# Q projection of the second half of the tokens: inside the attention loop, or as blocks after it; and one Newton pass less

### Which function is being tuned?

```
x = x + ga * attn(layernorm(x) * (1 + ca) + sa)
x = x + gb * ffn (layernorm(x) * (1 + cb) + sb)

def attn(h):
    q = h @ Wq.T + bq;  k = h @ Wk.T + bk;  v = h @ Wv.T + bv
    q = q * cos + rotate_half(q) * sin          # k the same
    def feats(x):
        n = sqrt(sum(x * x, -1))
        p = (x / max(n, 1e-6)) @ R.T
        return concat([sin(p), cos(p)], -1) / sqrt(F)
    kv  = einsum('bhsf,bhsd->bsfd', feats(k), v)   # per token, over heads
    out = einsum('bhsf,bsfd->bhsd', feats(q), kv)
    return out @ Wo.T + bo
```

### What was edited?

The Q products of `sh=1` leave the loop and become two blocks after it, made like all others: ScalarE copies the product from PSUM to bf16, and VectorE rotates the copy. Their weights, loaded ahead of the loop before, are issued after it in program order. All blocks use one function again, in which the load of a block's bias row takes the next of all eight lanes, not one of lanes 4 to 7. `emit_rsqrt` makes one Newton pass, not two; it serves the feature norm and the layer norm of `sh=1`.

```diff
@@ emit_rsqrt
-            for _ in range(2):
+            for _ in range(1):
@@
-        def emit_qkv_wdma(sh, ob):
+        def emit_qkv_block(sh, ob):
             wname, wbi = wsrc[ob]
             wkey = f"awblk{ob % 2}"
             sch.dma("gpsimd", ... dram[wname][wbi]), lanes=(4, 5, 6, 7), ...
             sch.dma("gpsimd", lambda g, bsrc=bsrc, ob=ob, brow=brow: g.dma_start(
                 brow, dram[bsrc][0:1, (ob % 2) * 512:(ob % 2) * 512 + 512]),
-                lanes=(4, 5, 6, 7), writes=[brkey])
-
-        def emit_qkv_chunk(sh, ob, t, direct=False):
...
+                writes=[brkey])
+            for t in range(8):
...
-                    if direct:
-                        srbk = pk
-                        srb3 = pv.rearrange("p (h d) -> p h d", h=4)
-                    else:
-                        srb_ = srb if t % 2 == 0 else amsb[0:128, 14592:15104]
...
+                    srb_ = srb if t % 2 == 0 else amsb[0:128, 14592:15104]
+                    sch.op("scalar", lambda s, pv=pv, srb_=srb_: s.copy(srb_[:], pv),
+                           reads=[pk], writes=W(ar_ms, srbk, srb_lo, srb_lo + 1024))
...
@@ the loop of sh=0
-        emit_qkv_wdma(1, 0)
-        emit_qkv_wdma(1, 1)
         for t in range(8):
             if t:
                 emit_mid_B(0, t - 1)
...
             emit_ln1_tile(1, t, True, None, lnxsA, ... vr=True)
-            if t:
-                emit_qkv_chunk(1, 0, t - 1, direct=True)
-                emit_qkv_chunk(1, 1, t - 1, direct=True)
         emit_mid_B(0, 7)
-        emit_qkv_chunk(1, 0, 7, direct=True)
-        emit_qkv_chunk(1, 1, 7, direct=True)
-        emit_qkv_wdma(1, 2)
-        emit_qkv_wdma(1, 3)
-        for t in range(8):
-            emit_qkv_chunk(1, 2, t)
...
+        for ob in range(6):
+            emit_qkv_block(1, ob)
```

More of the change, by code:

```diff
@@ L595, in emit_qkv_wdma @@
                 writes=W(ar_aw, wkey, (ob % 2) * 16384, (ob % 2 + 1) * 16384))
+            isq, isv = ob < 2, ob >= 4
             bsrc = ["bq", "bq", "bk", "bk", "bv", "bv"][ob]
@@ L629, in emit_qkv_chunk @@
                 else:
-                    if direct:
-                        srbk = pk
-                        srb3 = pv.rearrange("p (h d) -> p h d", h=4)
-                    else:
-                        srb_ = srb if t % 2 == 0 else amsb[0:128, 14592:15104]
[L635 to L639, removed]
+                    srb_ = srb if t % 2 == 0 else amsb[0:128, 14592:15104]
+                    srbk = "srb" + ("A" if t % 2 == 0 else "B")
+                    srb_lo = 19968 if t % 2 == 0 else 29184
+                    sch.op("scalar", lambda s, pv=pv, srb_=srb_: s.copy(srb_[:], pv),
+                           reads=[pk], writes=W(ar_ms, srbk, srb_lo, srb_lo + 1024))
                     dstbuf = qr_t(t) if isq else kr_t(t)
@@ L643, in emit_qkv_chunk @@
                     hoff = (ob % 2) * 512
+                    srb3 = srb_[:].rearrange("p (h d) -> p h d", h=4)
                     dst3 = dstbuf[:, hoff:hoff + 512].rearrange("p (h d) -> p h d", h=4)
@@ L666, in emit_qkv_chunk @@
                         writes=[dkey])
-        def emit_qkv_block(sh, ob):
-            emit_qkv_wdma(sh, ob)
-            for t in range(8):
-                emit_qkv_chunk(sh, ob, t)
         def emit_mid_A(sh, t):
```

### Where does the old version spend its time?

One profiled execution on the slowest core, in us unless ns is written; L12 is line 12 of the kernel. 1 busy time (PEld: TensorE's weight loads), 2 busy tenths in 40 slices (PEclk: granted clock), 3 DMA queues, 4 the chain that ended last, 5 costly groups with the idle time before them and its releaser, 6 DMA issues.

```text
span 3945.0 us, 32192 instructions; the slowest of 8 cores (3896.8 to 3945.0 us)
## 1 busy us (share of the span) xinstructions
PE 2536.2 (64%) x10824; PEld 1089.5 (28%) x10824; DVE 1355.4 (34%) x2504; ACT 370.1 (9%) x406; POOL 170.7 (4%) x294
## 2 busy tenths in 40 slices
PE   3359622232394333395379768995899579986886
PEld 1124211111131111132134323442344234432332
DVE  0466255545442455445622112221222022221203
ACT  0111211211111110201200000000000000000000
POOL 0000000000000011000000000000000000000000
PEclk8569855555697655696589879997899889997998
DMA  9514400000133553720054575339643864448548
GB/s 164 110 43 67 75 15 15 15 23 15 18 70 67 91 100 66 156 66 1 1 102 72 110 224 158 70 71 233 203 89 60 163 242 107 91 75 245 160 80 272
DMA packets 84939, 395.09 MB, mean 100 GB/s; under 512 B 7184, under 2 KB 7440, under 8 KB 75312
## 3 DMA queue, kind: packets, MB, share of 16 engines
q0 software_dynamic: 41536, 208.26, 29.9%
q1 hardware_dynamic: 33696, 146.98, 10.6%
q10 hardware_dynamic: 9552, 37.80, 2.9%
HBM read 538.26 MB, written 46.20 MB: 148 GB/s over the span
## 4 chain that ended last, share of the span: by engine, by line
PE 51%; DMA 23%; DVE 14%; issue 7%; ACT 3%; DVEq 0%; POOL 0%; ACTq 0%; POOLq 0%; SPq 0%
PE pb L1065 22%; PE pb L617 9%; PE pb L1141 9%; DMA AW<-wmod 7%; DMA AW<-w2i 5%; DMA AW<-w2scr 3%; PE pb L933 3%; DVE AMS L794 2%; DMA AW<-w1i 2%; PE pb L429 2%; DMA w2scr<-AW 2%; DMA AW<-w3i 2%; DVE AMS L1153 2%; PE pb L578 1%; DVE AMS L797 1%
## 5 line engine op out<-in xcount | busy, mean ns | idle before, releaser
L1065 PE MATMUL pb<-AHT,AW 128*128 128x512 bf16 x4608 | 1008.6, 381 | 60.3 <-DMA AW<-w1i 40.1
L1141 PE MATMUL pb<-AW,AOT 128*128 128x512 bf16 x2304 | 592.6, 423 | 281.1 <-DMA AW<-w2i 151.6
L1065 PEld LDWEIGHTS pb<-AHT,AW 128*128 128x128 bf16 x4608 | 450.8, 98 | 618.0 <-issue 87.2
L1141 PEld LDWEIGHTS pb<-AW,AOT 128*128 128x128 bf16 x2304 | 241.4, 107 | 632.3 <-issue 424.0
L617 PE MATMUL pb<-AW,AHT 128*128 128x512 bf16 x1536 | 375.0, 401 | 32.4 <-DVE AMS L661 19.4
L1153 DVE TENSOR_TENSOR AMS<-pb,AMS 128x2048 f32<-128x2048 f32 x40 | 91.7, 2292 | 717.4 <-PE pb L1141 715.4
L578 PE MATMUL pb<-identf,AX 128*128 128x128 f32 x256 | 98.3, 445 | 279.3 <-ACT AX L539 240.2
L429 PE MATMUL pb<-AW,scol 128*1 128x512 bf16 x384 | 133.5, 525 | 126.3 <-DMA AW<-wmod 110.5
L617 PEld LDWEIGHTS pb<-AW,AHT 128*128 128x128 bf16 x1536 | 149.8, 102 | 232.6 <-issue 89.1
L1091 DVE TENSOR_TENSOR AMS<-pb,AMS 128x1024 f32<-128x1024 f32 x64 | 78.4, 1225 | 381.0 <-PE pb L1065 381.0
L1089 ACT ACTIVATE AMS<-AMS 128x1024 f32<-128x1024 f32 x64 | 67.6, 1057 | 1467.9 <-DVE AMS L1086 1467.9
(11 more groups left out here) (152 smaller groups left out, 1659.2 us busy)
## 6 DMA issues: line engine op xcount, KB each, us to landing
AW<-w2scr SPq DMA_DIRECT2D x54, 2048.0 KB, 9.0
AW<-wmod POOLq DMA_DIRECT2D x24, 2048.0 KB, 19.1
w2scr<-AW ACTq DMA_DIRECT2D x18, 2048.0 KB
AW<-w1i POOLq DMA_DIRECT2D x32, 1024.0 KB, 8.2
AW<-w3i POOLq DMA_DIRECT2D x32, 1024.0 KB, 9.1
AW<-w2i POOLq DMA_DIRECT2D x16, 2048.0 KB, 23.2
AX<-xin SPq DMA_DIRECT2D x16, 1024.0 KB, 5.8
AW<-wqt POOLq DMA_DIRECT2D x4, 2048.0 KB, 17.4
```

What stands on the lines that cost most here:

```text
L1065: ins = tt.matmul(pu[:, th * 512:(th + 1) * 512], slot(sl)[:, ic * 128:(ic + 1) * 128], ahtb[:, ic * 1024 + th * 512: ic * 1024 + (th + 1) ...
L1141: ins = tt.matmul(pw[:, ob * 512:(ob + 1) * 512], hebuf[:, hc * 1024 + tau * 128: hc * 1024 + tau * 128 + 128], slot(ws)[:, ob * 512:(ob + ...
```

### What were the times without the change?

| | |
|---|---|
| times of two runs | 3951.13 and 4162.15 us (median 4056.64) |
| the profiled execution: time, span of its slowest core | 3946.58 us, 3945.0 us |
| busy: PE, VectorE, ScalarE, GpSimd | 64%, 34%, 9%, 4% |
| mean granted TensorE clock, cores | 0.79 |
| `sh=0` loop (495 to 1074 us): PE busy, VectorE busy, clock | 172.63, 303.76 us, 0.57 |
| K and V blocks of `sh=1` (1074 to 1216 us): PE, VectorE, clock | 129.90, 45.38 us, 0.96 |
| `sh=1` loop (1216 to 1680 us): PE, VectorE, clock | 146.88, 206.93 us, 0.60 |
| experts (1993 to 3945 us): PE busy, clock | 1601.19 us, 0.91 |
| L617 (Q, K, V products): idle of PE before them | 32.4 us, of it 19.4 until VectorE's L661 |

### What was predicted before the run?

The prediction took VectorE's chain to bound the first attention stage, at a low TensorE clock. Moving the Q products (72 us) and dropping a Newton pass (17 us) took 89 us from 3951 us: 3862 us, range 3830 to 3912 us.

### Faster or slower?

Run time went down by 1.9%.

The kernel before took 3951.64 us (median), the changed one 3875.3 us. The ratio is 0.9811, with a 95% interval of 0.9792 to 0.983: 76 us less, 1.9%. That is clearly faster; 2% lies inside the interval, so on which side of it the change falls is open. Programs on all 8 cores have executions in which the cores of a die get a lower clock; they are left out of every ratio here, and such cores out of every mean.

What follows compares the result with a forecast made beforehand.

Steps and rivals of the forecast that it cites:

- the place of the Q products: First attention loop: Q products and rotations, 135.8 us, leave the chain; 16 block products add 62 us plus 2; net 72 less.
- The wait for K's bias: Last pair, 22.7 us, holds the wait behind K's weights; K's first block loads during Q's second, so no new wait.
- The rival way: Q blocks start after their weights, next blocks wait 17 us loads: 50 to 90 us back; within 2% had 0.30.
- The Newton pass: Second pass costs 1.13 us; 16 first-stage calls on the chain give 17 us, eight second-stage calls during wmod loading nothing.
- The step that failed: Outside the first attention stage: no new load wait, second attention stage gives nothing, LN2 untouched; 89 us off the whole time.
- the stage's 89 us: First attention stage: 72 us from moving the Q products plus 17 us from the Newton pass, taken off 3951 us.

### Why the prediction came close, and what it missed

I had forecast 3862 us, 89 us less, within 3830 to 3912, and a change beyond 2% as likelier than not. Measured were 3875.3 us against 3951.6, 76 us less, 1.9% (ratio 0.9811, 0.9792 to 0.983). The time lies in the range. The measured middle is just short of 2%, and the interval leaves the side open.

**Main cause: the place of the Q products.** In the loop, PE and VectorE hand small pieces to each other, with the granted clock at 0.56 to 0.57. Two Q products and their rotations stood on that chain in each iteration, 15.0 us with nothing beside them. As blocks they cost 3.88 us each at a clock of 0.96, with the rotation hidden under the next product. With the move alone the kernel ran at 0.9832 of the time before, and the first loop with its blocks took 748.0 us in place of 816.8: 68.8 us less. The forecast had 72 for it: 135.8 us of products and rotations out of the loop, 64 us of blocks in.

Where the 68.8 come from can be read off. PE was busy with these products for 375.0 us before and 352.5 after: 22 us are the slower clock. PE also waited 19.4 us for the rotation and 11.0 for the K bias before, and not at all after. Behind the second rotation of each iteration it waited for the attention's operands; that wait fell from 183.0 to 166.4 us, 17 us. Together these are 70 us. A page of the Trainium skill, "TensorE: Matmul & The Clock Gate", in "Part 1: The HAM clock gate", has a PE that was idle at 1.2 GHz and a busy one at 2.4; the trace agrees, with 5.0 to 6.5 us for a first product after small work and 3.56 us for those behind it.

**The wait for K's bias** (16 us on the chain, behind K's weights, of which PE idled 11.0) was forecast to vanish, since K's first load now runs under a Q block. It did: with only the second Q product moved, K follows without a wait, and the stage is 42.9 us shorter, 6 of them from a shorter handover in the attention. The rival way, new load waits between blocks, did not occur: Q's weights were issued at 887 us, 60 us before their first product, and PE waited 0.0 us before the products.

**Nor was it mainly the shared PSUM bank.** With a bank of its own for the second product, and both still in the loop, the pair took 12.8 us and not 15.0, and the stage fell by 27 us, 6 of them from a shorter handover. The bank is worth some 21 us, under a third of what the move gives.

**The Newton pass** was taken as 1.13 us on the chain in 16 calls of the first stage, 17 us, and nothing in the second loop. As savings both hold in the traces: the stage took 748.0 us with two passes and 731.5 with one, 16.5 us; and with the second loop's eight passes put back, that loop is no longer (457.1 us against 461.5, the same four cores). There PE waits for the `wmod` loads. PE's idle time before those products, mean of the 8 cores in the second loop, rose from 68.6 to 80.1 us as the pass went away: 11.5 us more, against the 9 us saved. The groups by line of one core, in that loop, before:

```profile
L429 PE MATMUL pb<-AW,scol 128*1 128x512 bf16 x256 | 87.8, 519 | 78.3 <-DMA AW<-wmod 66.5 <-DVE AMS L746 11.8
```

and after:

```profile
L429 PE MATMUL pb<-AW,scol 128*1 128x512 bf16 x256 | 90.2, 530 | 90.1 <-DMA AW<-wmod 85.1 <-ACT AMS L734 4.9
```

**The step that failed is the one that put every other stage at nothing:** no new load wait was to appear, and the stage's 89 us came straight off the end. The stage gave 85.3 us (the move 3.2 less than its term, the pass 0.9 less), and the whole 76. A new load wait did appear, ahead of the first product, where the forecast did not look. A load waits for the earlier one on its semaphore, its lane, and the change lets the load of a bias row take the next of all eight lanes. In the changed kernel GpSimd held the first bias row for 16 to 19 us, until Q's first weights had landed, and issued Q's second weights only behind it, on one core at 129.6 us in place of 122.9. More of their load then fell beside that of the second `x` tile, and on the slowest cores the chain waited 15.94 us for that tile in place of 9.52. The stage up to the first product took 270.4 us in place of 266.4. The two other kernels with the new rule took 272.0 and 272.2 us. GpSimd's wait stands on every core of these three and on none of the five kernels with the old rule. No kernel had the rule alone, so this cause is read from traces and not shown by an experiment.

The second loop took 464.1 us in place of 457.0, 7 us longer and not equal. The lane rule is not enough for that, as with this rule and two passes it took 456.0 us. The three traces with one pass there have 461 to 464 us, the five with two 451 to 457; nothing in them shows why, and this stays open. The stage's 85 us, less 4 and 7, are 74, near the measured 76. The experts' 6 us, 1928 to 1934, lie within the 1928 to 1946 us that this stage took over the traces of all kernels, and whether the lane rule has a part in them is open. Each figure is from one execution, and the two traces differ by 67 us where the medians differ by 76.

**Nor does the pass pay everywhere.** Taken alone in the kernel before, it gave 1.0041 times the time (0.9996 to 1.0085), although it shortened the chain: in that build the transposes and evictions of the layer norms handed over later, by 0.1 us for every two blocks, 18.3 us a tile in place of 17.6, and 24 tiles gave back about 18 us. The changed kernel kept the short handover there. Nothing in the forecast gave a reason to count on that, so that its 17 us for the pass reached the end of the kernel was luck.

### What carries over to other kernels?

Work put into a loop that lives on handovers between engines is not free because an engine looks idle there: read what the next step of the chain waits for, and compare the piece's full length in the loop with its pace in a dense block. Before trusting an effect of under half a per cent, compare a stretch of code that both builds share. If its handovers differ, the difference is the build's, and the end-to-end time says nothing of the edit. In the stage that waited for loads here, a shorter vector chain only turned into waiting. And read every line of a change that moves a load in its queue, also one that looks like tidying: the load behind it moves too, and can meet another far from the code that was edited.

### What did the runs show of the hardware?

The handover between PE and VectorE was not equally long in every build, which I had not expected. A transpose and its eviction took 0.55 to 0.56 us in most kernels and 0.61 us in one, and an attention product waited 0.65 to 0.67 us for VectorE in three kernels and 0.75 to 0.80 us in the others, with instructions and data the same. Within a build it held on all cores, and the one that was run again kept it on another chip. Over a whole kernel the first is worth some 18 us, as much as the Newton pass, and the second about 12 us between the three kernels and the kernel before. What in a build sets it, no run here shows. "Perfetto Trace Analysis" of the Trainium skill, section "Per-engine timelines", has the profiler end a vector instruction before its semaphore update has reached the other engines. The trace agrees in so far as the extra 0.1 us of two blocks lies in the gaps, 0.45 us instead of 0.35 before the transposes that wait for VectorE, while two evictions stay at 0.73 us. The gaps before two evictions, where VectorE waits for PE, grew alike, 0.49 us instead of 0.38.
